# Attention block on one core: value sums take turns in the score banks, second unit's rows placed on chip, two loads in pieces

**Profile.** The page is one execution under the profiler, slowest core; times in us unless marked ns, Lnnn a source line. Parts: engine busy times, 40 slices in busy tenths (PEclk is TensorE's granted clock), DMA queues, the critical chain, the costliest instruction groups (busy, mean ns, idle before and its releaser), DMA issues.

```text
span 474.3 us, 25575 instructions
## 1 busy us (share of the span) xinstructions
PE 435.3 (92%) x10948; PEld 289.1 (61%) x10948; DVE 380.7 (80%) x840; ACT 384.1 (81%) x818; POOL 174.9 (37%) x502
## 2 busy tenths in 40 slices
PE   5599898999999999999999999999999999999971
PEld 1366664766676566665666675765665766757550
DVE  4577689799898988888989898889798998988007
ACT  3368787899998868898888887789898898988962
POOL 6245444657856213461612121125325211111101
PEclk9999899999999999999999999999999999999996
DMA  4546223130323200200100101000100000000000
GB/s 136 144 118 169 76 53 102 27 86 5 86 67 83 54 3 4 53 4 3 54 25 24 34 3 53 5 3 3 54 4 3 27 3 3 3 5 3 3 3 22
DMA packets 10684, 19.08 MB, mean 40 GB/s; under 512 B 1531, under 2 KB 7027, under 8 KB 10491
## 3 DMA queue, kind: packets, MB, share of 16 engines
q1 hardware_dynamic: 9988, 16.43, 12.8%
q0 software_dynamic: 224, 0.55, 0.4%
q10 hardware_dynamic: 360, 0.48, 0.4%
HBM read 11.78 MB, written 4.19 MB: 34 GB/s over the span
## 4 chain that ended last, share of the span: by engine, by line
PE 72%; ACT 11%; DVE 7%; issue 4%; DMA 2%; POOL 2%; SPq 1%; ACTq 0%; DVEq 0%; POOLq 0%
PE o_bank L847 22%; PE t_bank L840 22%; PE s_all L821 21%; ACT probs L683 6%; DVE tile_max L1099 4%; ACT q_aug L700 3%; PE t_bank L903 2%; PE t_bank L895 1%; DMA k_aug<-k_parts_dram 1%; PE t_bank L905 1%; ACT more_sums L689 1%; PE t_bank L789 1%; PE t_bank L798 1%; PE t_bank L925 1%; DMA q2l_sb<-in_q2lT 1%
## 5 line engine op out<-in xcount | busy, mean ns | idle before, releaser
L683 ACT ACTIVATE probs<-t_bank 128x512 f32<-128x512 f32 (+3 forms) x640 | 314.1, 534 | 55.5 <-PE t_bank L840 42.8
L840 PE MATMUL t_bank<-q_aug,k_aug 99*32 99x512 bf16 (+3 forms) x2560 | 245.7, 351 | 10.0 <-ACT q_aug L700 5.4
L1099 DVE TENSOR_REDUCE tile_max<-s_all 128x2 f32<-128x1024 f32 x192 | 228.8, 1220 | 27.0 <-PE s_all L821 24.2
L821 PE MATMUL s_all<-k_aug,q_aug 72*32 72x512 bf16 (+3 forms) x2560 | 240.5, 351 | 7.8 <-DMA k_aug<-k_parts_dram 2.5
L847 PE MATMUL o_bank<-probs,v_head 128*32 128x128 f32 x4352 | 224.2, 272 | 1.1 <-POOL probs L515 1.1
L847 PEld LDWEIGHTS o_bank<-probs,v_head 128*32 128x32 f32 x4352 | 143.6, 110 | 52.8 <-POOL probs L515 1.8
L821 PEld LDWEIGHTS s_all<-k_aug,q_aug 72*32 72x32 bf16 x2560 | 76.0, 96 | 41.8 <-DVE tile_max L1099 24.9
L840 PEld LDWEIGHTS t_bank<-q_aug,k_aug 99*32 99x32 bf16 x2560 | 76.5, 95 | 40.3 <-ACT q_aug L700 16.0
L1112 DVE CUSTOM_DVE_ANT_0 masked_scores<-s_all,mask 128x128 bf16<-128x128 f32 x192 | 86.3, 488 | 15.1 <-PE s_all L821 8.4
L515 POOL TENSOR_SCALAR_AFFINE_SELECT probs<-probs 128x512 f32<-128x512 f32 x64 | 40.8, 637 | 53.9 <-ACT probs L683 35.5
L503 POOL CAST max_parts<-neg_max 128x4 bf16<-128x4 f32 x63 | 12.2, 193 | 124.1 <-DVE neg_max L1118 123.5
(11 more groups left out here) (129 smaller groups left out, 244.9 us busy)
## 6 DMA issues: line engine op xcount, KB each, us to landing
q_aug<-q_parts_dram SPq DMA_DIRECT2D x15, 288.0 KB
k_aug<-k_parts_dram SPq DMA_DIRECT2D x45, 96.0 KB
k_aug<-k_aug SPq DMA_DIRECT2D x3, 432.0 KB
q_parts_dram<-q_parts SPq DMA_DIRECT2D x10, 128.0 KB, 2.6
k_parts_dram<-k_parts SPq DMA_DIRECT2D x10, 128.0 KB, 3.4
xT_sb<-in_xT SPq DMA_DIRECT2D x3, 256.0 KB, 3.6
out<-z SPq DMA_DIRECT2D x3, 256.0 KB, 2.3
xT_sb<-in_xT ACTq DMA_DIRECT2D x1, 256.0 KB, 3.4
```

The source lines that it names most:

```text
L683: act.activation(probs[:, p + o:p + CW], t_bank[BANK_T[g] % T_RING][:, o:CW], ACT.Exp).then_inc(t_exped, 1)
L821: mm = pe.matmul(s_bank[i % S_RING][m:m + COL, 0:w], q_aug[0:ROWS, u % Q_RING, r * BT + m:r * BT + m + COL], keys, start=True, stop=c > 0)
L840: mm = pe.matmul(bank[m:m + COL, o:CW], k_aug[0:MAXED, j // BC, h, j % BC * BT + m:j % BC * BT + m + COL], q_aug[0:MAXED, u % Q_RING, o:CW ...
L1099: dve.tensor_reduce(tile_max[:, u % M_RING, r:r + 2, cc], scores, AX.X, ALU.max).then_inc(s_reduced, 1)
```

**Old kernel.**

| what | before |
|---|---|
| median of 3 runs | 475.17 us (474.82 to 476.86) |
| the profiled execution's own time | 476.1 us |
| its span in the trace | 474.3 us |
| busy: TensorE / weight load / ScalarE / VectorE / GpSimd | 435.3 / 289.1 / 384.1 / 380.7 / 174.9 us |
| granted TensorE clock, mean | 0.984 |
| chain that ended last | PE 72%, ACT 11%, DVE 7%, issue 4%, DMA 2%, POOL 2% |

**Task.**

```python
logits = jnp.einsum('bthl,bsl->bhts', q_lat, latent_k) / math.sqrt(l)
logits = jnp.where(causal[None, None], logits, jnp.float32(-1e+30))
attn = jax.nn.softmax(logits, axis=-1)
ctx_lat = jnp.einsum('bhts,bsl->bhtl', attn, latent_v)
heads = jnp.einsum('bhtl,hld->bthd', ctx_lat, v_up)
out = heads.reshape(b, t, h * d) @ Wout.T
...
x = _layernorm(x + attention(x), axis=-1)
x = _layernorm(x + ffn(x), axis=-1)
```

**Patch.** The values' sums have no bank of their own any more: at the first value tile of each triplet they take the bank that comes next in a rotation of four, and the bank of the triplet before goes to the end of the rotation. Value tiles stand in their regular slots at each triplet, and ScalarE copies the sums behind the exponential and the turned maximum of the slot, not ahead of them. Unit 1's rows of `q_aug` and `k_aug` are written from the parts on chip by six transfers that GpSimd issues; the load from DRAM that followed has two units and not three. The input `x`, 1 MB in one transfer at slot 20, becomes 16 transfers of 64 KB, and each copy of the rows of ones (432 KB, at slots 22, 80 and 180) becomes four, of four heads each, from slots 24, 84 and 184 on.

```diff
-    VALUES_END = [F[u + 1] - 1 + LAG + (c == 0 and h % 3 == 0) for u, (c, h) in enumerate(UNITS)]
-    S_RING, T_RING, Q_RING, P_RING, M_RING = 4, 3, 12, 16, 8
+    VALUES_END = [F[u + 1] - 1 + LAG for u in range(NU)]
+    S_RING, T_BANKS, Q_RING, P_RING, M_RING = 4, 4, 12, 16, 8
...
-    VALUE_SLOT = [F[u] + LAG + (max(j, 3 + j // 2) if h % 3 == 0 else j) for u, (c, h) in enumerate(UNITS) for j in range(SIZE[u])]
-    DIAGONAL_SLOT = [[VALUES_END[u] - 1 + n // 2 if c == 0 and h % 3 == 0
-                      else VALUES_END[u] - DIAGONAL + 1 + n for n in range(DIAGONAL)] for u, (c, h) in enumerate(UNITS)]
+    PV_AT = {g + LAG: g for g in range(NT) if g - F[UNIT_OF[g]] < BC * UNITS[UNIT_OF[g]][0]}
+    DIAGONAL_AT = {VALUES_END[u] - DIAGONAL + 1 + n: (u, n) for u in range(NU) for n in range(DIAGONAL)}
...
-    ONES_AT = {22: 1, 80: 2, 180: 3}
-    TAIL_AT = 20
+    ONES_AT = {first + 4 * n: (c, 4 * n) for c, first in ((1, 24), (2, 84), (3, 184)) for n in range(4)}
+    TAIL_AT = 42
+    X_AT = {first + 4 * b: c * BC + b for c, first in enumerate((46, 150, 330, 500)) for b in range(BC)}
...
-    WEIGHTS_AT = {40 + 4 * n: n for n in range(9)}
-    LOADS = [(0, 1), (1, 3)] + [(u, 4) for u in range(4, NU, 4)]
+    WEIGHTS_AT = {52 + 4 * n: n for n in range(9)}
+    LOADS = [(0, 1), (1, 1), (2, 2)] + [(u, 4) for u in range(4, NU, 4)]
...
-    BANKS = [("w", 0), ("w", 1), ("q", 2)]
-    BANK_T, BANK_V, BANK_M, BANK_S = {}, {}, {}, {}
-    BANK_H, BANK_ATTEND, BANK_Y, BANK_F = {}, {}, {}, {}
+    BANK_USES = []
+    free = [(0, ("w", 0)), (1, ("w", 1)), (2, ("q", 2)), (3, ("q", 3))]
+    BANK_T, BANK_V, BANK_M, BANK_S, BANK_H, BANK_ATTEND, BANK_Y, BANK_F, BANK_O = {}, {}, {}, {}, {}, {}, {}, {}, {}
+    def borrow(table, kind, i):
+        bank, before = free.pop(0)
+        table[i] = len(BANK_USES)
+        BANK_USES.append((bank, before))
+        if kind == "o" and i:
+            free.append((BANK_USES[BANK_O[i - 1]][0], ("o", i - 1)))
+        elif kind != "o":
+            free.append((bank, (kind, i)))
+    FIRST_VALUES_AT = {}
+    for n, (c, t) in enumerate(TRIPLETS):
+        u = c * H + 3 * t
+        FIRST_VALUES_AT[F[u] + LAG if c else VALUES_END[u] - DIAGONAL + 1] = n
     for g in SLOTS:
         if 0 <= g < NT:
-            BANK_T[g] = len(BANKS)
-            BANKS.append(("t", g))
-        if g in COPY_MAX_AT:
-            BANK_M[COPY_MAX_AT[g]] = len(BANKS)
-            BANKS.append(("m", COPY_MAX_AT[g]))
+            borrow(BANK_T, "t", g)
+        if g in TURN_AT:
+            borrow(BANK_M, "m", TURN_AT[g])
...
+        if g in FIRST_VALUES_AT:
+            borrow(BANK_O, "o", FIRST_VALUES_AT[g])
+        if g in COPY_MAX_AT and g not in TURN_AT:
+            borrow(BANK_M, "m", COPY_MAX_AT[g])
...
-        t_bank = [ctx.enter_context(nc.psum_tensor(f"t_bank{n}", [BT, CW], f32)) for n in range(T_RING)]
-        o_bank = ctx.enter_context(nc.psum_tensor("o_bank", [BT, CW], f32))
-        o_sums = o_bank[:, 0:BT]
-        o_more = o_bank[0:VW, BT:2 * BT]
+        t_bank = [ctx.enter_context(nc.psum_tensor(f"t_bank{n}", [BT, CW], f32)) for n in range(T_BANKS)]
         s_bank = [s_all[:, n * CW:(n + 1) * CW] for n in range(S_RING)]
-        project_bank = [t_bank[0], t_bank[1], t_bank[2], o_bank, t_bank[0], t_bank[1], s_bank[2], s_bank[3]]
+        project_bank = [t_bank[0], t_bank[1], t_bank[2], t_bank[3], t_bank[0], t_bank[1], s_bank[2], s_bank[3]]
...
+        def used_bank(n):
+            return t_bank[BANK_USES[n][0]]
...
-        def direct_q_rows(i):
-            rows = q_parts[0:D, 0, i, :].rearrange("d (o t) -> d o t", o=1)
-            return q_aug[i * PARTS * D:(i + 1) * PARTS * D, 0, :], rows.broadcast_to([D, PARTS, CW])
-        def direct_k_rows(i):
-            return k_aug[i * PARTS * D:(i + 1) * PARTS * D, 0, 0, :], k_parts[0:D, 0, :, :]
+        def direct_q_rows(h, i):
+            rows = q_parts[h * D:(h + 1) * D, 0, i, :].rearrange("d (o t) -> d o t", o=1)
+            return q_aug[i * PARTS * D:(i + 1) * PARTS * D, h, :], rows.broadcast_to([D, PARTS, CW])
+        def direct_k_rows(h, i):
+            return k_aug[i * PARTS * D:(i + 1) * PARTS * D, 0, h, :], k_parts[h * D:(h + 1) * D, 0, :, :]
...
-                    c = ONES_AT[g]
-                    sp.dma_start(k_aug[ROWS:MAXED, c, :, :], k_aug[ROWS:MAXED, 0, :, :]).then_inc(ones_copied[c], 16)
+                    c, h = ONES_AT[g]
...
+                    sp.dma_start(k_aug[ROWS:MAXED, c, h:h + 4, :], k_aug[ROWS:MAXED, 0, h:h + 4, :]).then_inc(ones_copied[c], 16)
...
-                    sp.dma_start(x_sb[:], x.rearrange("(b p) e -> p b e", p=BT)).then_inc(tail_loaded, 16)
+                if g in X_AT:
+                    b = X_AT[g]
+                    sp.dma_start(x_sb[:, b, :], x[b * BT:(b + 1) * BT, :]).then_inc(x_loaded[b // BC], 16)
...
-            pool.dma_start(*direct_k_rows(1)).then_inc(rows_direct_pool, 16)
+            pool.dma_start(*direct_k_rows(0, 1)).then_inc(rows_direct_pool[0], 16)
+            for i in range(PARTS):
+                pool.dma_start(*direct_q_rows(1, i)).then_inc(rows_direct_pool[1], 16)
+            for i in range(PARTS):
+                pool.dma_start(*direct_k_rows(1, i)).then_inc(rows_direct_pool[1], 16)
...
+                act.activation(more_sums[:, n % 2, :], used_bank(BANK_O[n])[0:VW, BT:2 * BT], ACT.Copy).then_inc(sums_copied, 1)
+                act.activation(sums[:, n % 2, :], used_bank(BANK_O[n])[:, 0:BT], ACT.Copy).then_inc(sums_copied, 1)
...
-                if g in COPY_SUMS_AT:
-                    copy_sums(COPY_SUMS_AT[g])
                 if 0 <= g < NT:
                     exp_tile(g)
                 if g in COPY_MAX_AT:
                     copy_max(COPY_MAX_AT[g])
                 if g in VALUES_AT:
                     copy_values(VALUES_AT[g])
+                if g in COPY_SUMS_AT:
+                    copy_sums(COPY_SUMS_AT[g])
...
-                if n >= T_RING:
-                    kind, i = BANKS[n - T_RING]
-                    taken = {"t": t_exped, "q": rest_ready, "w": whole_copied, "v": values_copied, "m": max_copied,
-                             "s": sums_taken, "h": heads_copied, "attend": attn_copied, "y": y_copied, "f": ffn_rounded}[kind]
-                    pe.wait_ge(taken, i + 1)
-                return t_bank[n % T_RING]
+                kind, i = BANK_USES[n][1]
+                taken = {"t": t_exped, "q": rest_ready, "w": whole_copied, "v": values_copied, "m": max_copied,
+                         "s": sums_taken, "h": heads_copied, "attend": attn_copied, "y": y_copied, "f": ffn_rounded,
+                         "o": sums_copied}[kind]
+                pe.wait_ge(taken, 2 * (i + 1) if kind == "o" else i + 1)
+                return used_bank(n)
...
-                        pe.wait_ge(rows_direct_pool, 16)
+                        pe.wait_ge(rows_direct_pool[0], 16)
+                    elif u == 1:
+                        pe.wait_ge(rows_direct_pool[1], 16 * 2 * PARTS)
                     else:
-                        n = LOAD_OF[u] - 1
+                        n = LOAD_OF[u] - 2
...
+            def sums_bank(u):
+                c, h = UNITS[u]
+                return used_bank(BANK_O[c * 6 + h // 3])
...
-                    pe.wait_ge(sums_copied, 2 * n)
-                if u == 0:
-                    pe.wait_ge(rest_ready, EARLY)
+                    claim(BANK_O[n])
...
-                for i in range(max(g - LAG - BC, 0), min(g + 1, NT)):
-                    u = UNIT_OF[i]
-                    if VALUE_SLOT[i] == g and i - F[u] < BC * UNITS[u][0]:
-                        value_tile(i)
-                for u in range(NU):
-                    for step in range(DIAGONAL):
-                        if DIAGONAL_SLOT[u][step] == g:
-                            value_diagonal(u, step)
+                if g in PV_AT:
+                    value_tile(PV_AT[g])
+                if g in DIAGONAL_AT:
+                    value_diagonal(*DIAGONAL_AT[g])
```

More of the change, by code:

```diff
@@ L149, in postln_block_kernel @@
         if g in VALUES_AT:
-            BANK_V[VALUES_AT[g]] = len(BANKS)
-            BANKS.append(("v", VALUES_AT[g]))
+            borrow(BANK_V, "v", VALUES_AT[g])
         if g in TURN_SUMS_AT:
-            BANK_S[TURN_SUMS_AT[g]] = len(BANKS)
-            BANKS.append(("s", TURN_SUMS_AT[g]))
+            borrow(BANK_S, "s", TURN_SUMS_AT[g])
         if g in TURN_HEADS_AT:
-            BANK_H[TURN_HEADS_AT[g]] = len(BANKS)
-            BANKS.append(("h", TURN_HEADS_AT[g]))
+            borrow(BANK_H, "h", TURN_HEADS_AT[g])
@@ L158, in postln_block_kernel @@
         if g in ATTEND_AT:
-            BANK_ATTEND[ATTEND_AT[g]] = len(BANKS)
-            BANKS.append(("attend", ATTEND_AT[g]))
+            borrow(BANK_ATTEND, "attend", ATTEND_AT[g])
         if g in TURN_Y_AT:
-            BANK_Y[TURN_Y_AT[g]] = len(BANKS)
-            BANKS.append(("y", TURN_Y_AT[g]))
+            borrow(BANK_Y, "y", TURN_Y_AT[g])
         if g in LINEAR_AT:
```

(55 more changed lines are left out.)

**Forecast.** The prediction took TensorE to bound the kernel, busy 48.34 us of 50 from 100 us on. Its terms, 2.0 + 1.8 + 1.8 + 1.0 = 6.6 us, gave 468.6 us, range 464.5 to 473.0.

**Effect.** Run time went down by 1.6%.

The kernel after took 468.5 us (median of 4 runs, 466.6 to 469.2) beside 475.0 us for the kernel before (474.54 to 476.86). The ratio over the runs of both kernels is 0.9839, 95% interval [0.9803, 0.9875], or 7.6 us of 475; the two medians lie 6.5 us apart. The profiled execution took 469.2 us, its span is 467.4 us, where the one before had 474.3 us.

The account below looks back on a forecast made before the run.

Parts of the forecast that it names:

- the exchange of triplets in the long stretch: From 100 us on: sums copied behind the exponential remove some of TensorE's 3.8 us wait, against a shorter ring; counted 1.0 us.
- little is to be had in the long stretch, since TensorE is busy 48.34 us of 50 and waits only 3.8 us for exponentials: From 100 us on: TensorE bounds the kernel, so most gain must come from the first 60 us; 1.0 us counted here.
- unit 1's rows on chip take 2.0 us from the startup: Startup: TensorE's 2.46 us wait for unit 1's rows shrinks by about 2.4 us; 2.0 counted, as two units still use DRAM.
- the stop of 1.8 us near 49 us is instructions that come late behind large loads, and pieces let them through: Near 49 us: TensorE's 1.79 us stop inside a matmul group, behind x and the ones; cutting the loads gains 1.8 us.
- half of the time lost to the slow clock comes back, 1.8 us: After both early stops: clock 0.91 loses 1.8 us in each 20 us window; shorter stops may return half, 1.8 us.
- The three terms of the first 60 us: First 60 us: unit 1's rows 2.0 us, the stop near 49 us 1.8 us, the slow clock 1.8 us.
- each exchange costs a wait of 0.5 us, for the ring of banks is one shorter there, 12 us in all: At 24 exchanges: ScalarE has no slack for the shorter ring, giving about 481 us after early gains; slower given 0.08.

**Why the prediction's sum was right and its parts were not.**

The measured 468.5 us is the predicted 468.6 us, but by errors that offset each other: that the number came out is luck. The main cause of the gain is the exchange of triplets in the long stretch (the passing from one triplet's sums to the next), with the value tiles in their regular slots and ScalarE's copies of the sums behind the exponential. The prediction put it at 1.0 us. Alone it made the kernel 5.9 us faster (ratio 0.9875 [0.9828, 0.9922]). By the last exponential the kernel after is 7.9 us ahead of the kernel before, and 5.8 us of this lead arise behind score tile 64, the end of the first chunk.

- Step "little is to be had in the long stretch, since TensorE is busy 48.34 us of 50 and waits only 3.8 us for exponentials": this step failed. Each exchange cost some 0.6 us more before than after in the last two chunks (9.13 us against 8.47 us for 12 slots in the last one). Little of it stood in the list of TensorE's waits: as the page of the profile says, ends of matmuls are modelled, so a busy TensorE is not one at its peak. The weight loads, which run ahead of the matmuls, waited 12.6 us for exponentials before and 2.5 us after. Moving the value tiles three slots later saved nothing in the slots that they left, where ScalarE's 0.50 us for an exponential sets the pace, and cost time in the slots with two, 0.82 to 0.88 us against 0.61 to 0.66. With the value tiles put late again and all else as after, that gain was gone (9.13 us for the 12 slots again); with ScalarE's copies of the sums alone put ahead of the exponential again, half was left (3.0 us of 5.8).
- Step "unit 1's rows on chip take 2.0 us from the startup": the wait itself went, and unit 1's score tiles started 2.8 us sooner, but placing its rows alone gave a ratio of 0.9972 [0.9935, 1.0009], about 1.3 us, not clear of no change. In its trace the lead of 3.4 us at tile 4 was 2.5 us at tile 16, for TensorE stopped 0.8 us near 31 us, waiting for nothing that the profile shows. With x and the rows of ones changed as well such stops took 1.3 and 0.5 us, and in the kernel after 0.4 and 1.2 us, beside 1.1 us of waits for the next rows from DRAM; its lead at tile 16 was 1.4 us.
- Step "the stop of 1.8 us near 49 us is instructions that come late behind large loads, and pieces let them through": the reading fits the runs; that cutting as such lets them through is not shown. With x and the rows of ones in pieces alone the kernel gained 2.3 us (ratio 0.9951 [0.9929, 0.9974]) and the stop was gone; with the loads whole and only unit 1's rows moved it came again at the same matmul, with 1.2 us. But with the cutting x was also moved out of this stretch: from 43 to 47 us the DMA engines were busy 99% of the time before and 2% with the pieces, so moving alone may have done it. That TensorE waited there for its instructions is inferred from the place, in the middle of a group without a semaphore, and from the times of the instruction blocks (last section).
- Step "half of the time lost to the slow clock comes back, 1.8 us": near 49 us this was about right. The stop and the clock behind it together gave 2.6 us in the trace with pieces alone (between tiles 28 and 36), where the prediction had 1.8 and about 0.9. The other half of the term belongs to the startup. There the clock no longer fell with unit 1's rows on chip (granted 1.00 from 20 to 40 us, 0.91 before), but the whole lead at tile 16 was 2.0 to 2.5 us with the old exchange, which the term for the rows had used up already.
- What the sum left out: the parts don't add. The three terms of the first 60 us came to 5.6 us; the loads alone shortened the span by 4.5 us, and with the new exchange only 2.1 us of lead were left at the end of the first chunk. Exchange alone and loads alone shortened the span by 5.0 and 4.5 us, both together by 6.9, and what is missing is lost in the first chunk. As far as the traces tell, the stop near 49 us was counted twice (with the exchange alone it shrank to 0.4 us by itself, and the lead grew by 1.7 us there), and the kernel after has a stop of its own, 1.2 us before a group of the turned maxima. This split is read from single traces and was not tested.
- The rival, "each exchange costs a wait of 0.5 us, for the ring of banks is one shorter there, 12 us in all": no row shows it. Behind 100 us the list of TensorE's waits has none for an exponential left. The waits of after do have one new row, in the first chunk:

```profile
PE t_bank L858 <- ACT turned L712: 2.9, 4, 0.7
```

There a score tile claims the bank that still holds the turned sums. It comes three claims behind them, as in the kernel before, so the ring is not shorter at this place. By the schedule the cause is another: since the value tiles of some units of the first chunk now end a slot earlier, the copy of a turned maximum falls into the slot of the turned sums (slots 21, 33, 45 and 57; before, the two stood in neighbouring slots), and ScalarE does it first:

```profile
41.66 0.59 ACT L716 ACTIVATE q_aug<-t_bank 3x512 bf16<-3x512 f32 x1 [0.42 <-PE t_bank L917]
42.27 0.28 ACT L712 ACTIVATE turned<-t_bank 128x128 f32<-128x128 f32 x1
```

The exchange alone has the same wait (2.7 us, 4 times). The run with late value tiles, which keeps the new rotation of banks but has the old slots, has none, and neither have the runs with the old exchange. No run moved the copy of the maximum alone.

**What to carry to other kernels.**

When the work of a schedule is moved to later slots to spare a wait, ask which engine sets the pace of the slots that it leaves: if it is another one, the move saves nothing there and costs its full time where the work is doubled up. On an engine that the profile shows 97% busy, look for lost time in the weight loads' waits and in the distance between the same instructions, not in its own idle time. Measure parts of a change alone before adding them: a stop that one part removes may be gone by the other part as well, and a total that comes out right is no proof of its terms. A load that is cut into pieces and moved at once tells nothing of which of the two helped.

**What was not expected of the hardware.**

While two transfers, x with 1 MB and the rows of ones with 432 KB, filled the DMA engines, a compute engine that needed neither came to a stop. The DMA section of before for 46 to 50 us:

```profile
q1 hardware_dynamic: 146, 0.63, 54.3%
q8 instruction: 1, 0.02, 1.9%
```

In these 4 us the data queue took 54.3% of the 16 engines' time, one packet of the instruction queue passed, and TensorE stood 1.8 us. The Trainium skill, "Runtime: NRT & Kernel Launch", section "Instruction fetch mechanics", says that each engine's instructions are refilled in 16 KiB blocks by DMA and that this is mostly hidden. The trace agrees on the block (one packet of 16384 bytes), but with the DMA engines this full (99% busy from 43 to 47 us) it was not hidden: 1.8 us in the trace of before, 1.2 us with unit 1's rows moved, 0.4 us with the exchange moved.

The packets' times in the traces support this reading. Before, one block of this queue began at 39.47 us and the next only at 46.71 us, when the data queue was running empty; it was in at 47.90 us, and TensorE went on 1.2 us later. In the two other stops of this kind TensorE went on 1.4 us after the block was in, and the blocks had begun 5.2 and 5.3 us apart. The same two blocks began 4.1 us apart with pieces alone, where nothing stopped. The profile does not say whose instructions a block holds, so the link stays an inference. The shorter stops near 27 to 33 us, which the kernel after has too, also ended 1.3 to 1.7 us behind such a block, so the change did not rid the kernel of them.

Such a stop can have a second price: before, the granted clock was 0.91 in both windows in which TensorE had stood (20 to 40 us, behind the wait for unit 1's rows, and 40 to 60 us) and 1.00 in both with the loads alone changed. It does not always: with unit 1's rows moved alone TensorE stood 1.2 us near 46 us, and the granted clock was 1.00 in both windows.
